# Attention kernel: row sums moved from products with ones to the exponentials of the score chunks

### What is the reference?

```python
qk = jnp.einsum('bhdq,bhdl->bhql', qh, kh) * scale
sm = jax.nn.softmax(qk, axis=-1)
ret = jnp.einsum('bhql,bhdl->bhdq', sm, vh)
...
x = x + _L0_xattn_ref(_layernorm(x, axis=-1), ctx_2048, ...)
x = x + _L0_ffn_ref(_layernorm(x, axis=-1), ...)
x = x + _L1_xattn_ref(_layernorm(x, axis=-1), ctx_2048, ctx_2048, L1_xattn_gamma)
x = x + _L1_ffn_ref(_layernorm(x, axis=-1), ...)
```

### What does the change do?

The exponential of each score chunk is now taken too, on ScalarE, with its row sum as a by-product (`weights` itself isn't used). Its logarithm (`ln`) is subtracted from the negative maximum, so that the key chunk's exponential is already divided by the sum. The products with ones, the pair sums on GpSimd, and the Ln and Exp of the sums go; the result is scaled and added in one instruction of VectorE. The scale of the scores is now in the query's norm. Layer norms and the split of the keys move from ScalarE and VectorE to GpSimd, the normalization of the first softmax from ScalarE to VectorE. A score bank is now freed by ScalarE. The last batch's rows are normalized, routed and sent in two halves; there are three buffers of rows instead of two. Fewer slot fills come ahead of the first batch (18, not 24), and the ones rows and the split of the low-rank weights come later on GpSimd. TensorE gets products of the identity that nobody reads. All tables are new (those of single engines are left out here).

```diff
-PREPARE = 64
...
-TENSOR_TAIL = {"sums0": -4, "sums2": -3.5, "sums1": 0.25}
-SCALAR_TAIL = {"sums": 0.75, "expand": 2.75}
-VECTOR_TAIL = {"inv": 4, "add": 5.5}
...
-WEIGHTED = 6.75
-LEAD = 5
-
-FIRST_FILLS = 24
+PREPARE = 68
...
+GPSIMD_OUT = {"rstd": 2.75, "send": 45.5}
...
+VECTOR_TAIL = {"add": 2.25}
+
+TENSOR_MAX = {"max": 2.5}
+SCALAR_MAX = {"ln": 1.25, "max": 2.75}
+VECTOR_MAX = {"shift": 1.25, "max_lo": 4.25}
+SYNC_MAX = {"max": 7.75}
+
+SUMS = 0.75
...
+GPSIMD_NEXT = {"rstd": 2.75, "send": 38.75}
...
+GPSIMD_LAST = {"rstd": 18.75, "send": 34.5}
+SYNC_LAST = {"out": 19.5}
+SEND_STEPS = 2, 1, 1
+
+
+def halves_of(s, nbatch):
+
+    return (0, 1) if s < nbatch - 1 else (s - nbatch + 1,)
+WEIGHTED = 5.5
+LEAD = 6
+
+KEEP_BUSY = {"c0": 0, "c1": 0, "c2": 0, "c3": 0, "c4": 0, "c5": 0, "c6": 0, "c7": 0, "c8": 0, "c9": 0, "c10": 0, "c11": 0, "c12": 0, "c13": 0, "c14": 0, "c15": 1, "c16": 0, "c17": 0, "c18": 0, "c19": 0, "c20": 2, "c21": 0, "c22": 0, "c23": 0, "c24": 0, "c25": 0, "c26": 0, "c27": 0, "c28": 0, "c29": 0, "c30": 0, "c31": 0}
+START_BUSY = {"theta": 0, "phi": 8, "g": 1, "s0": 1, "t0": 1, "lat0": 0, "s1": 0, "t1": 4, "lat1": 0, "s2": 0, "t2": 0, "lat2": 0, "s3": 8, "t3": 0, "lat3": 4, "mean": 8, "o0": 0, "o1": 0, "x0": 6, "b00": 0, "b01": 0, "b02": 1, "b03": 0, "f0": 0, "x1": 0, "b10": 0, "b11": 0, "b12": 1, "b13": 0, "f1": 0, "lora": 0, "gated": 0}
+END_BUSY = {"x0a": 16, "x1a": 0, "routea": 5, "placea": 24, "x0b": 24, "x1b": 24, "routeb": 17, "placeb": 2}
+
+FIRST_FILLS = 18
...
-        if "add" in core and n // H4 % C == 1:
-            out.append((n + 1, 2, ("add", n)))
+        if "total" in core:
+            out.append((n - AHEAD + SUMS, 1, ("score", n)))
...
             def score_chunk(n):
                 b, head, c, h = place(n)
-                take(2 + n % 2, n // 2)
+                bank = 2 + n % NSCORE
+                take(bank, n // NSCORE)
+                for _ in range(KEEP_BUSY.get(f"c{n % BC}", 0)):
+                    e.matmul(psum[bank][:, 0:P], ident[:, :], ident[:, :], start=True, stop=True)
                 if n % BC < HPH:
                     w.wait_ge(q_in[b % 2][h], 16 * 3 * (b // 2 + 1))
                     w.wait_ge(k_in[b % 2][h], 16 * 3 * (b // 2 + 1))
-                e.matmul(psum[2 + n % 2][:, :], q_st[b % 2][0:SK, head, c * P:(c + 1) * P], k_st[b % 2][0:SK, head, :],
-                         start=True, stop=True).then_inc(full[2 + n % 2], 1)
+                e.matmul(psum[bank][:, :], q_st[b % 2][0:SK, head, c * P:(c + 1) * P], k_st[b % 2][0:SK, head, :],
+                         start=True, stop=True).then_inc(full[bank], 1)
...
-                bank, done = turn_of("tail", what[:4], quad)
-                if what == "max":
-                    n = C * H4 * (quad + 1) // 2
-                    w.wait_ge(free[2], n)
-                    w.wait_ge(free[3], n)
-                    cols = max_col[quad % 2][:, :, :].rearrange("p h c -> p (h c)")
-                    e.transpose(bank[0:H4 * C, 0:P], cols, ident[:, :]).then_inc(done, 1)
-                elif what == "sums0":
-                    w.wait_ge(p_sum_ok, H4 * (quad + 1))
-                    for h in range(H4):
-                        m = e.matmul(bank[h * DQ:(h + 1) * DQ, :], ones[:, 0:DQ], p_sum[:, h, :], start=True, stop=False)
-                    m.then_inc(p_sum_read, 1)
-                elif what in ("sums2", "sums1"):
-                    step = C * quad + (C - 2 if what == "sums2" else C - 1)
-                    w.wait_ge(free[0], H4 // 2 * (step + 1))
-                    w.wait_ge(free[1], H4 // 2 * (step + 1))
-                    for h in range(H4):
-                        m = e.matmul(bank[h * DQ:(h + 1) * DQ, :], ones[:, 0:DQ], p_t[step % 2][:, h, :], start=False,
-                                     stop=what == "sums1")
-                    m.then_inc(done if what == "sums1" else sums_mid, 1)
-
-            def dispatch(b, what, _):
+                bank, done = turn_of("tail", what, quad)
+                w.wait_ge(shift_ok, quad + 1)
+                cols = shift[quad % 2][:, :, :].rearrange("p h c -> p (h c)")
+                e.transpose(bank[0:H4 * C, 0:P], cols, ident[:, :]).then_inc(done, 1)
...
+            def keep_busy(count):
+
+                for _ in range(count):
+                    e.matmul(psum[0][:, 0:P], ident[:, :], ident[:, :], start=True, stop=True)
+
+            ended = False
             for _, ev in tensor_order:
+                if ev[0] == "prep" and ev[1] == 0:
+                    keep_busy(START_BUSY.get(ev[2], 0))
+                if ev[0] == "disp" and ended:
+                    keep_busy(END_BUSY.get(ev[2] + "ab"[ev[1] - B + 1], 0))
+                if ev[0] == "pv" and ev[1] == B * BC // H4 - 1:
+                    ended = True
...
-                if what in ("xn0", "xn1"):
-                    w.wait_ge(x_in[b % NX], 16 * (b // NX + 1))
-                    w.wait_ge(x_rstd_ok, b + 1)
-                    if b:
-                        made("prep", "phi", b - 1)
-                        made("prep", "g", b - 1)
-                    norm_apply(xn, xb, x_rstd, x_off, int(what[2]), xn_ok)
-                elif what == "theta":
...
-                elif what in ("n0", "n1", "n2", "n3"):
-                    c = int(what[1])
-                    w.wait_ge(norm_ok, C * b + c + 1)
-                    e.activation(prob[:, c, :], prob[:, c, :], ACT.Copy, scale=exp_sum[:, c:c + 1]).then_inc(prob_ok, 1)
...
-                elif what in ("k_hi0", "k_hi1"):
-                    k = int(what[4])
-                    w.wait_ge(ctx_in[b % 2], 16 * (b // 2 + 1))
-                    for c in range(C):
-                        made("prep", f"t{c}", b)
-                    e.copy(k_hi[:, k, :], cb[:, k, :]).then_inc(k_hi_ok, 1)
-                elif what in ("xn40", "xn41"):
+                elif what in ("q_hi0", "q_hi1"):
                     w.wait_ge(rstd4_ok, b + 1)
-                    made("prep", "x0", b)
-                    made("prep", "x1", b)
-                    norm_apply(xn2, xb, row_rstd, row_off, int(what[3]), xn4_ok)
-                elif what in ("q_hi0", "q_hi1"):
-                    k = int(what[4])
-                    w.wait_ge(xn4_ok, 2 * b + k + 1)
                     made("prep", "b0", b)
                     made("prep", "b1", b)
-                    e.copy(q_hi[:, k, :], xn2[:, k, :]).then_inc(q_hi_ok, 1)
+                    norm_apply(q_hi, xb, row_rstd, row_off, int(what[4]), q_hi_ok)
+
+            def score_chunk(n):
+                step, h = divmod(n, H4)
+                quad, c = divmod(step, C)
+                if c == 0 and h == 0 and quad >= 2:
+                    w.wait_ge(log_sum_ok, quad - 1)
+                w.wait_ge(score_max, n + 1)
+                e.activation(weights[n % 2][:, :], psum[2 + n % NSCORE][:, :], ACT.Exp, bias=max_col[quad % 2][:, h, c:c + 1],
+                             accum_out=sum_col[quad % 2][:, h, c:c + 1]).then_inc(free[2 + n % NSCORE], 1)
...
-                    quad, j = divmod(step - 2, C)
-                    if j < 2:
-                        w.wait_ge(p_sum_ok, H4 * quad + h + 1)
-                    elif j == C - 2:
-                        w.wait_ge(sums_mid, quad + 1)
-                    else:
-                        made("tail", "sums", quad)
-                e.activation(p_t[step % 2][:, h, :], psum[n % 2][:, :], ACT.Exp, scale=SCALE).then_inc(free[n % 2], 1)
+                e.activation(p_t[step % 2][:, h, :], psum[n % 2][:, :], ACT.Exp).then_inc(free[n % 2], 1)
 
             def finish_quad(quad, what):
-                if what == "max":
+                if what == "ln":
+                    for i in range(NSCORE):
+                        w.wait_ge(free[2 + i], scores_before(i, C * H4 * (quad + 1)))
+                    if quad >= 2:
+                        w.wait_ge(shift_ok, quad - 1)
+                    e.activation(log_col[quad % 2][:, :, :], sum_col[quad % 2][:, :, :], ACT.Ln).then_inc(log_sum_ok, 1)
...
-                elif what == "sums":
-                    bank, done = filled("tail", "sums", quad)
-                    if quad:
-                        w.wait_ge(pv_free, quad)
-                    e.activation(sum_sb[:, :], bank[:, :], ACT.Ln).then_inc(done, 1)
-                elif what == "expand":
-                    bank, n = use["tail", "sums", quad]
-                    w.wait_ge(free[bank], n + 1)
-                    e.activation(sum_sb[:, :], sum_sb[:, :], ACT.Exp, scale=-1.0).then_inc(inv_ok, 1)
...
+                elif what in ("n0", "n1", "n2", "n3"):
+                    c = int(what[1])
+                    w.wait_ge(norm_ok, C * b + c + 1)
+                    e.tensor_scalar(prob[:, c, :], prob[:, c, :], exp_sum[:, c:c + 1], None, ALU.mult).then_inc(prob_ok, 1)
...
-                if c == 0 and h == 0 and quad >= 2:
-                    made("tail", "max", quad - 2)
-                w.wait_ge(full[2 + n % 2], n // 2 + 1)
```

(140 more changed lines are left out.)

245 lines of the change are left out of this document (120 added, 125 removed), and 9 rows, old and new, of tables (SCALAR, TENSOR, VECTOR).

### Where does the old version spend its time?

One profiled execution on the slowest core, in us unless ns is written; L12 is line 12 of the kernel. 1 busy time (PEld: TensorE's weight loads), 2 busy tenths in 40 slices (PEclk: granted clock), 3 DMA queues, 4 the chain that ended last, 5 costly groups with the idle time before them and its releaser, 6 DMA issues.

```text
span 1677.5 us, 25739 instructions
## 1 busy us (share of the span) xinstructions
PE 1511.8 (90%) x8528; PEld 976.3 (58%) x8528; DVE 1282.6 (76%) x2866; ACT 989.3 (59%) x1874; POOL 789.1 (47%) x893
## 2 busy tenths in 40 slices
PE   5789999999999999999999989617999999999970
PEld 2444454554554554544544544217999999999960
DVE  2476688788788788788788787427999999999950
ACT  3446656656656656656656655405776776777740
POOL 4121243564564564554554555772444434444450
PEclk8889999999999999999999999858999999999995
DMA  9979872644734633623523422027999999999969
GB/s 327 287 236 305 257 249 89 215 128 134 219 120 132 211 109 118 191 88 104 161 82 88 121 66 69 23 88 258 314 312 300 316 305 310 310 303 315 300 93 197
DMA packets 156099, 329.25 MB, mean 196 GB/s; under 512 B 28010, under 2 KB 38122, under 8 KB 154944
## 3 DMA queue, kind: packets, MB, share of 16 engines
q1 hardware_dynamic: 115968, 247.80, 44.1%
q0 software_dynamic: 40000, 79.82, 21.8%
HBM read 149.64 MB, written 173.21 MB: 192 GB/s over the span
## 4 chain that ended last, share of the span: by engine, by line
PE 75%; DVE 7%; SPq 6%; issue 3%; POOL 3%; DMA 3%; ACT 1%; POOLq 0%; DVEq 0%; ACTq 0%
PE bank L701 7%; PE bank L692 6%; PE bank L713 6%; PE bank L810 6%; PE bank L812 6%; PE bank L811 5%; PE bank L670 5%; PE bank L735 3%; PE bank L796 3%; SPq L446 2%; POOL slot_rows L1510 2%; PE bank L615 2%; SPq L493 2%; DVE max_col L1221 2%; PE bank L643 2%
## 5 line engine op out<-in xcount | busy, mean ns | idle before, releaser
L1221 DVE TENSOR_REDUCE max_col<-bank 128x1 f32<-128x512 f32 x512 | 340.4, 682 | 151.6 <-PE bank L692 151.0
L967 ACT ACTIVATE p_t<-bank 128x512 f32<-128x512 f32 x512 | 294.2, 597 | 210.3 <-PE bank L701 206.0
L1510 POOL DMA_INDIRECT slot_rows<-row,slot_i x256 | 255.6, 998 | 77.1 <-issue 77.1
L701 PE MATMUL bank<-q_stack,k_stack 98*128 98x512 f32 x512 | 275.5, 541 | 11.7 <-DMA q_stack<-max_lo 7.5
L1498 POOL TENSOR_TENSOR p_sum<-p_t 128x512 f32<-128x512 f32 x128 | 167.7, 1316 | 198.1 <-ACT p_t L967 196.3
L810 PE MATMUL bank<-x_slots_t_hi,gate_up_hi 128*128 128x256 f32 x768 | 227.8, 297 | 1.7 <-DVE x_slots_t_lo L1352 1.4
L812 PE MATMUL bank<-x_slots_t_lo,gate_up_hi 128*128 128x256 f32 x768 | 217.6, 283 | 0.0
L811 PE MATMUL bank<-x_slots_t_hi,gate_up_lo 128*128 128x256 f32 x768 | 217.2, 283 | 0.0
L692 PE MATMUL bank<-k_stack,q_stack 96*128 96x512 f32 x512 | 212.2, 416 | 4.7 <-DVE max_col L1221 4.0
L701 PEld LDWEIGHTS bank<-q_stack,k_stack 98*128 98x128 f32 x512 | 97.0, 190 | 199.2 <-issue 176.8
L1552 POOL DMA_INDIRECT out_rows<-y_slots,row_ids x64 | 102.0, 1593 | 155.8 <-ACT y_slots L1049 141.9
(11 more groups left out here) (187 smaller groups left out, 3078.9 us busy)
## 6 DMA issues: line engine op xcount, KB each, us to landing
gate_up<-in_gate_up SPq DMA_DIRECT2D x64, 768.0 KB, 8.1
slot_rows<-row SPq DMA_DIRECT2D x64, 577.0 KB, 8.0
x_slots<-slot_rows SPq DMA_DIRECT2D x64, 577.0 KB, 6.2
k_stack<-prob SPq DMA_DIRECT2D x192, 128.0 KB, 4.2
down<-in_down SPq DMA_DIRECT2D x64, 384.0 KB, 8.7
q_stack<-x_t SPq DMA_DIRECT2D x128, 128.0 KB, 2.4
out_rows_odd<-row SPq DMA_DIRECT2D x17, 512.0 KB, 5.7
x<-in_x SPq DMA_DIRECT2D x16, 512.0 KB, 3.7
```

The source lines that it names most:

```text
L701: e.matmul(psum[n % 2][:, :], k_st[b % 2][0:SKM, head, j * P:(j + 1) * P], q_st[b % 2][0:SKM, head, :], start=True, stop=True).then_inc(fu ...
L967: e.activation(p_t[step % 2][:, h, :], psum[n % 2][:, :], ACT.Exp, scale=SCALE).then_inc(free[n % 2], 1)
L1221: e.tensor_reduce(max_col[quad % 2][:, h, c:c + 1], psum[2 + n % 2][:, :], X, ALU.max, negate=True).then_inc(free[2 + n % 2], 1)
L1510: e.indirect_dma_start(out=slots_dram, in_=rows[b % 2][:, k, :], in_offset=None, out_offset=bass.IndirectOffsetOnAxis(ap=slot_i[b % 2][:, ...
```

### How long did it take before?

| | |
|---|---|
| time, median of 3 runs | 1679.24 us (1676.18 to 1680.16) |
| profiled execution, its own time / span | 1679.2 us / 1677.5 us |
| TensorE busy | 1511.8 us (90%) |
| VectorE busy | 1282.6 us (76%) |
| ScalarE busy | 989.3 us (59%) |
| GpSimd busy | 789.1 us (47%) |
| products with ones, L735 and L728, in one batch (651 to 714 us) | 4.3 and 2.1 us |

### Faster or slower?

Slower: a run takes 4.4% more time than it did.

The kernel after takes 1751.97 us (median of 8 runs, 1746.7 to 1757.44) against 1679.45 us before, a ratio of 1.0435 (95% interval 1.0417 to 1.0454): 73 us slower.

The account below looks back on a forecast made before the run. The prediction took the first stage's bound to move from TensorE to ScalarE, at 61.3 us per batch. From 1679 us it subtracted 23 (16 batches), 25 (between the stages) and 6 (start): about 1625 us, range 1595 to 1657.

Parts of the forecast that it names:

- Step 1: First stage, TensorE: 6.4 us of products with ones removed per batch, so alone it could do one in some 57 us.
- Step 2: First stage, ScalarE: 32 exponentials with a sum add 28 us, 9 us net go; near 60 us, it becomes the bound.
- Step 3: First stage: in-order queues and a two-reader score bank leave ScalarE some gaps; 61.3 us per batch, about 23 us gained in 16.
- Step 4: Start: six fewer slot fills, 1.4 us each, ahead of the first stacks, and later ones rows give about 6 us.
- Step 5: Between the stages: 8 last sends instead of 32, up to 31 us; routing of the last half limits the gain to about 25.
- counter-case: First stage: score bank held across VectorE and ScalarE stretches a batch to 66.5 us, total 1710 us; slower at 0.10.

### Why was the prediction wrong?

The forecast was 1625 us, 54 us faster; the kernel is 73 us slower.

**The main cause.** The loss is waiting: no engine is full, and the operations that the change added or moved hold up the others in their fixed orders. Two of them make up most of it. With the exponentials of the score chunks left out of the kernel after, the ratio is 1.0254 instead of 1.0435, 30 us less; with the layer norms back on ScalarE (0.81 us each there, 2.1 to 2.3 us on GpSimd) it is 1.0237, 33 us less; with both it is 1.0047, 65 us less, nearly the sum. A third edit alone, VectorE's copy of the low-rank product moved behind its product in the tables, gives 29 us (1.0263). It was not tried together with the others, so the three prices need not add up.

The kernel before shows the same. The exponentials added alone to it make a batch 8.3 us longer (62.84 to 71.10 us, total +7.8%), though ScalarE, which they keep busy for some 21 us per batch, had been idle for 36% of the time. All that the change removes, left out of the kernel before alone, gives back only 1.7 us per batch (61.11 us, total -2.1%). Both together, in the old order and on the old engines, come to 73.72 us per batch (+9.7%). The new tables and moved operations bring that down to the measured 67.55 us, but not below 62.84. What stays open: without exponentials and with the norms on ScalarE a batch of the new order still takes 64.49 us against 61.11 us for the old order with the removals alone. Of these 3.4 us the low-rank copy is a likely part (it gave 1.6 us by itself); the scaling of the probabilities on VectorE, the split of the keys on GpSimd and the other table entries were not tried one by one.

**Step 1: TensorE could do a batch in 57 us without the products with ones.** Right of its work alone: with nothing but the removals its busy time fell from 62.0 to 56.7 us per batch. Wrong was that the batch would follow down to the next full engine. The batch fell by only 1.7 us, as TensorE then waited 50.7 of 700 us (9.2 before), for ScalarE's probabilities and VectorE's maxima above all; its time at half clock in 14 batches rose from 13.7 to 37.5 us.

**Step 2: the bound moves to ScalarE, near 60 us of work per batch.** It didn't. The sum counted 683 ns plus 196 ns for each exponential with a sum, but the records overlap: in the kernel after, the next activation starts 0.66 us after an exponential with a sum, 0.57 us after an activation with a bias and no sum, and 0.48 us after a plain exponential. So 32 exponentials with a sum are 21 us and not 28:

```profile
703.84 0.69 ACT L921 ACTIVATE theta<-bank,lat_b 128x512 f32<-128x512 f32 x1
704.41 0.61 ACT L970 ACTIVATE p_t<-bank 128x512 f32<-128x512 f32 x1
...
706.03 0.73 ACT L960 ACTIVATE weights<-bank,max_col 128x512 f32<-128x512 f32 x1
706.60 0.25 ACT L960 ACTIVATION_READ_ACCUMULATOR weights<-bank,max_col 128x1 f32 x1
706.69 0.65 ACT L970 ACTIVATE p_t<-bank 128x512 f32<-128x512 f32 x1
707.17 0.75 ACT L960 ACTIVATE weights<-bank,max_col 128x512 f32<-128x512 f32 x1
```

ScalarE was busy for 546.62 of 700 us, 52.7 us per batch. The Trainium skill, "ScalarE: Activation LUTs", section "What ACT_TABLE_LOAD costs", gives 280 ns plus 0.833 ns per element for an activation with a pointer bias, by which 512 elements would be an estimated 706 ns; the mean of 700 ns in the trace agrees.

So the forecast reached a batch of 61.3 us by a bound that isn't there, and missed the 67.55 us that waits make. After the change no engine is over 93% busy.

**Step 3: waits leave ScalarE "some gaps", 1.3 us of them.** This is the term that made the forecast wrong. The sum allowed ScalarE 1.3 us of idle time per batch; in the kernel after it was idle for 14.8 us of the 67.55, and TensorE, the fullest engine, for 7.4% of the time. The clock was not in the sum at all: of the 14 batches 98.4 us ran at half clock, 84.7 more than before. At most half of that is lost time, so at most 3.0 us of the 4.7 per batch (an estimate, as waits hide a part).

**Step 4: about 6 us gained at the start.** It became 19.7 us lost. The six fewer slot fills do let the sync queue finish them earlier (at 38 instead of 48 us), but it then waits. GpSimd has the split of the low-rank weights and a set of ones rows (3.51 us) ahead of the last part of the keys (a half of the tile `prob`), which it makes only at 55.30 us, so that the first key stack is issued at 56.66 instead of 48.42 us. GpSimd of the kernel after:

```profile
50.39 1.26 POOL L1468 TENSOR_TENSOR lora_lo<-p_t 1x512 fp32r<-1x512 f32 x1
51.71 3.51 POOL L1474 MEMSET k_stack<- 2x4096 f32 x1
55.30 1.27 POOL L1511 TENSOR_TENSOR prob<-ctx,prob 128x512 fp32r<-128x512 f32 x1
```

The first transpose of the maxima comes at 106.8 instead of 92.1 us, the first key chunk at 120.7 instead of 98.6 us. Two runs show further parts of the 19.7 us. With the norms on ScalarE the first add comes 10.3 us earlier, though the first key stack is issued at 56.00 us, hardly sooner. Without the identity products the key stack is issued at 52.16 us and the first add comes 4.7 us earlier. The place of the ones rows and of the split was not tried by itself.

**Step 5: about 25 us gained between the stages, by 8 last sends in place of 32.** Right in mechanism and nearly in size: from the last add to the first product of the experts 62.5 became 40.9 us, 21.6 less. But the stretch from the first half of the last batch but one to the last add takes 65.7 instead of 51.9 us, and that takes 13.8 of them back. Without the exponentials it takes 59.6 us.

**The counter-case** of the prediction named a batch of 66.5 us by a score bank held across VectorE and ScalarE, at 10%. The size was close, and that was luck: in the new order, with the bank freed by VectorE and ScalarE's exponentials kept in number and size, a batch took 66.74 instead of 67.55 us, so the held bank is 0.8 of the 4.7 us. In the old order, with the exponentials added alone, TensorE's largest wait was for the exponential that frees the bank (30.9 of 700 us), so the mechanism is seen there; its share was not measured.

### What carries over to other kernels?

In a kernel of in-order engines tied by semaphores, work taken off the fullest engine is worth what the others can follow: ask what each waits for once it is no longer hidden (here 6.4 us of work gave 1.7 us), and whether TensorE's idle gaps will then cost clock. A second reader on a short chain (product, maximum, exponential, bank free) must be priced as latency for everything behind it, and not by whether its engine has time to spare (here ScalarE had been idle for 36% of the time, and the batch still grew by 8.3 us). The same holds for a step moved to an engine with room on which it takes longer: four norms per batch on GpSimd cost 33 us in all. In tables of order, look for an instruction placed ahead of its input: one engine waited 4.0 us per batch there, and six numbers that halved this wait made the batch of the whole kernel 1.6 us shorter.

### What did the runs show of the hardware?

With the score exponentials added to the kernel before, leaving out the row sums (products with ones, pair sums, their Ln and Exp) made it slower: a batch took 71.10 us with them and 73.72 us without, at 51.2 and 215.0 us of half clock in 14 batches. Less work for a TensorE that already waits went with a lower clock; that the clock alone made the difference is not shown.

A one-input scaling of 128x512 fp32 on GpSimd, with two per-partition operands, took 2.08 and 2.34 us, where a cast of the same shape took 0.61 to 0.63 us on the same engine and the activation on ScalarE 0.81 us. The Trainium skill ("GPSIMD Engine Reference", section "4.1 Engine selection") calls one-input work there roughly line-rate; the cast agrees, this form does not, and the measurement decides.

The accumulator's read, about 0.2 us long in the records, adds only about 0.09 us to ScalarE's pace: in the trace of the kernel after, the next activation starts 0.66 us after an exponential with bias and sum (706.03 us) and 0.57 us after an activation of the same shape with a bias and no sum (703.84 us).
